# Two stacked graph-attention blocks: the drain of the last graph reordered over the engines

**Trace summary.** One profiled execution on the slowest core, in us unless ns is written; L12 is line 12 of the kernel. 1 busy time (PEld: TensorE's weight loads), 2 busy tenths in 40 slices (PEclk: granted clock), 3 DMA queues, 4 the chain that ended last, 5 costly groups with the idle time before them and its releaser, 6 DMA issues.

```text
span 857.6 us, 16865 instructions
## 1 busy us (share of the span) xinstructions
PE 825.1 (96%) x6179; PEld 779.1 (91%) x6179; DVE 661.5 (77%) x1767; ACT 561.3 (65%) x1215; POOL 357.2 (42%) x375
## 2 busy tenths in 40 slices
PE   8888979999999999999999999999999999999996
PEld 8887969999999999999999999999999899999884
DVE  5838788787878878787887878788787878868634
ACT  3645766667676766767676676767667676765643
POOL 1633534434354443435444343544444454433330
PEclk9999989999999999999999999999999999999999
DMA  6112120211311021121203112120211211010001
GB/s 227 50 50 62 51 62 2 87 50 51 86 50 63 26 88 49 51 87 51 63 25 88 50 50 86 51 62 25 88 50 50 87 50 62 2 38 26 1 26 50
DMA packets 40001, 48.77 MB, mean 57 GB/s; under 512 B 8032, under 2 KB 25328, under 8 KB 39920
## 3 DMA queue, kind: packets, MB, share of 16 engines
q1 hardware_dynamic: 39920, 47.69, 17.9%
HBM read 39.20 MB, written 8.49 MB: 56 GB/s over the span
## 4 chain that ended last, share of the span: by engine, by line
PE 68%; ACT 13%; DVE 8%; POOL 7%; issue 3%; DMA 0%; DVEq 0%; ACTq 0%
PE proj L1138 26%; PE sums L1172 21%; PE sums L1211 12%; POOL hT L415 4%; ACT hn L509 3%; ACT whole L485 3%; ACT hT L491 3%; PE rows L1155 2%; DVE elu L870 2%; ACT elu L515 2%; PE turn L1189 2%; POOL rstd L396 2%; PE turn L1260 1%; DVE prob L846 1%; PE rows L1147 1%
## 5 line engine op out<-in xcount | busy, mean ns | idle before, releaser
L846 DVE SCALAR_TENSOR_TENSOR prob<-rows,r,mask 128x512 f32<-128x512 f32 x320 | 223.8, 743 | 46.0 <-PE rows L1155 46.0
L1172 PE MATMUL sums<-y,prob 128*128 128x129 f32 x2048 | 246.7, 278 | 2.0 <-issue 1.5
L1172 PEld LDWEIGHTS sums<-y,prob 128*128 128x128 f32 x2048 | 238.9, 194 | 4.7 <-issue 2.1
L1138 PE MATMUL proj<-w,hT 128*128 128x264 f32 (+2 forms) x1152 | 157.7, 293 | 1.6 <-POOL hT L415 1.1
L1138 PEld LDWEIGHTS proj<-w,hT 128*128 128x128 f32 x1152 | 146.7, 192 | 3.6 <-POOL hT L415 1.3
L476 ACT COPY xl<-proj 128x258 f32<-128x258 f32 (+2 forms) x256 | 94.5, 374 | 76.4 <-PE proj L1138 73.2
L415 POOL TENSOR_TENSOR hT<-whole,hT 128x512 fp32r<-128x512 f32 x62 | 77.8, 1278 | 139.4 <-ACT hT L491 139.4
L415 POOL TENSOR_TENSOR h2T<-whole,h2T 128x512 fp32r<-128x512 f32 x64 | 82.2, 1284 | 109.4 <-ACT h2T L491 109.4
L1172 PE MATMUL sums<-xl,prob 128*128 128x257 f32 x512 | 114.0, 380 | 0.6 <-DVE z L862 0.6
L1211 PE MATMUL sums<-xl,prob 128*128 128x256 f32 x480 | 110.3, 378 | 0.0
L1172 PEld LDWEIGHTS sums<-xl,prob 128*128 128x128 f32 x512 | 95.8, 190 | 14.3 <-DVE z L862 0.8
(11 more groups left out here) (107 smaller groups left out, 1070.3 us busy)
## 6 DMA issues: line engine op xcount, KB each, us to landing
adj_in<-in_adj SPq DMA_DIRECT2D x16, 1024.0 KB, 5.1
reach_row<-reach_dram SPq DMA_DIRECT2D x47, 256.0 KB, 3.6
x_in<-in_x SPq DMA_DIRECT2D x16, 512.0 KB, 3.8
out_x<-o SPq DMA_DIRECT2D x15, 512.0 KB, 3.0
prob<-in_L_gnn_W SPq DMA_DIRECT2D x1, 512.0 KB, 4.6
xl<-in_L_gnn_W SPq DMA_DIRECT2D x1, 512.0 KB, 7.2
out_x<-prob SPq DMA_DIRECT2D x2, 256.0 KB, 2.2
xl<-in_L_gnn_W SPq DMA_DIRECT2D x1, 256.0 KB, 7.4
```

Source lines behind the costliest of these rows:

```text
L846: nc.vector.scalar_tensor_tensor(out=into[:, c, :], in0=rows_b[k][:], scalar=sc.r[:, c, i:i + 1], in1=mask[b.slot][:, c, :], op0=ALU.max, ...
L1138: last = nc.tensor.matmul(proj_b[b][:, 0:n], parts[a][:, k, c * P:(c + 1) * P], w[v][k], start=(k == 0 and a == 0 and v == 0), stop=(k == ...
L1172: last = nc.tensor.matmul(sums_b[k][:, j * n:(j + 1) * n], weight[:, c, d * P:(d + 1) * P], y(c), start=(c == 0), stop=(c == NC - 1))
```

**Old kernel.**

| | us |
|---|---|
| median of 3 runs | 864.82 |
| lowest, highest | 862.24, 865.13 |
| profiled execution, its own time | 859.38 |
| its span in the trace | 857.6 |

**Reference program.**

```python
h = relu(layernorm(x))
x = x + gat2(adj, h)               # per head: leaky(s_i + s_j), masked softmax, weighted sum, elu; then one wide head
h = relu(layernorm(x))             # "norm2" / "hn2"
Wh = h @ W                         # "proj3"
e = leaky((Wh @ a1)[:, :, None] + (Wh @ a2)[:, None, :])
e = where(adj > 0, e, -9e15)
attention = softmax(e, axis=1)     # over the rows i: its sum is a per-row factor of Wh ("scale3")
x = x + leaky(attention @ Wh)      # "sum3", "leaky_out", "add_out"
```

**Modification.**

- In step 16 the two halves of the last graph's second norm are split from PSUM: ScalarE writes the rounded half (`last_hi`), VectorE the lesser one (`last_lesser`). GpSimd takes no part in it.
- The `leaky_out` of graph 14's first half stands behind the last graph's normalisation on ScalarE.
- The third quarter of graph 14's third sum goes from step 17 to step 16, in place of 22 idle transposes; in step 17, 18 of them stand where 4 stood.
- In step 17 VectorE's exponent and weight passes alternate, and ScalarE runs two exponents, then the `leaky_out` of graph 14's second half, then feature scaling and the other two exponents in turn.

```diff
--- before.py
+++ after.py
@@ -106,9 +106,9 @@
 
     sum3 = [("sum3", a, s.late) for a in range(2)] if s.late else []
     if s.t == BATCHES:
-        spare = [("sum3", 0, s.tail)]
+        spare = [("sum3", a, s.tail) for a in range(2)]
     elif s.last:
-        spare = [("sum3", 1, graph(BATCHES - 2)), ("sum3", 0, s.tail), ("sum3", 1, s.tail)]
+        spare = [("sum3", a, s.tail) for a in range(2)]
     else:
         spare = []
     return (sum3 + uses(("head0", 2), ("sum2", NC))(s) + spare
@@ -453,7 +453,7 @@
                     rstd(s.back, 1, norm2)
                 if s.front:
                     lesser(s, "elu0", 0, h2T, 0)
-                if s.back:
+                if s.front and s.back:
                     for c in range(KC):
                         lesser(s, "hn2", c, norm2.T, c)
                 if s.t == BATCHES:
@@ -495,6 +495,12 @@
                 use, b = TURN.use(s, "hn1", k)
                 act.wait_ge(turn_full, use + 1)
                 nc.scalar.activation(norm1.T[0][:, k, :], turn_b[b][:], ACT.Relu, bias=0.0).then_inc(turn_free, 1)
+
+            def last_hi(s, k):
+
+                use, b = TURN.use(s, "hn2", k)
+                act.wait_ge(turn_full, use + 1)
+                nc.scalar.activation(norm2.T[0][:, k, :], turn_b[b][:], ACT.Relu, bias=0.0).then_inc(turn_free, 1)
 
             def score_exps(b, which, sc, low):
 
@@ -597,18 +603,18 @@
                     nc.scalar.activation(low_row[:], rows_b[b][:], ACT.Copy, scale=SLOPE).then_inc(low_row_made, 1)
                 if s.front:
                     proj1(s, 3)
-                if s.tail:
+                if s.tail and not s.last:
                     exps3(s, 0)
                 if s.t == 0:
                     normalise(s.after, 0, norm1, x_in[s.after.slot], range(NC // 2, NC))
-                if s.tail:
+                if s.tail and not s.last:
                     exps3(s, 1)
                     exps3(s, 2)
                 if s.back:
                     from_proj(s, "proj2", 0, xl2[:, 0, :])
                 if s.front:
                     score_exps(s.front, 0, sc1, y1[:, :, :, HEAD_DIM])
-                if s.tail:
+                if s.tail and not s.last:
                     exps3(s, 3)
                 if s.back:
                     from_proj(s, "proj2", 1, xl2[:, 1, :])
@@ -624,9 +630,13 @@
                     mask_turned(s, 0)
                     mask_turned(s, 1)
                 if s.last:
+                    exps3(s, 0)
+                    exps3(s, 1)
+                    leaky_out(graph(BATCHES - 2), 1)
                     for c in range(NC):
                         scale3(s, c)
-                    leaky_out(graph(BATCHES - 2), 1)
+                        if c + 2 < NC:
+                            exps3(s, c + 2)
                     leaky_out(s.tail, 0)
                     leaky_out(s.tail, 1)
                 if s.back:
@@ -649,8 +659,6 @@
                 if s.tail and not s.last:
                     for c in range(NC):
                         scale3(s, c)
-                if s.t == BATCHES:
-                    leaky_out(s.tail, 0)
                 if s.after and s.t != 0:
                     normalise(s.after, 0, norm1, x_in[s.after.slot], range(NC) if s.front else range(NC // 2, NC))
                 if s.front:
@@ -669,13 +677,18 @@
                     normalise(s.back, 1, norm2, xb[s.back.third], range(NC // 2))
                 if s.back:
                     normalise(s.back, 1, norm2, xb[s.back.third], range(NC // 2, NC))
+                if s.t == BATCHES:
+                    leaky_out(s.tail, 0)
                 if s.front:
                     turned_hi(s, "elu0", 0, h2T, 0)
                     elu_exp(1, SUMS.use(s, "head1", 1)[0])
                 if s.back:
                     for k in range(KC):
-                        turned_whole(s, "hn2", k, ACT.Relu, 0.0)
-                        turned_hi(s, "hn2", k, norm2.T, k)
+                        if s.t == BATCHES:
+                            last_hi(s, k)
+                        else:
+                            turned_whole(s, "hn2", k, ACT.Relu, 0.0)
+                            turned_hi(s, "hn2", k, norm2.T, k)
                 if s.front:
                     elu_exp(2, SUMS.use(s, "head2", 1)[0])
                     elu_turned(s, 1)
@@ -740,6 +753,14 @@
                 dve.wait_ge(turn_free, i + 1)
                 nc.vector.scalar_tensor_tensor(out=norm1.T[1][:, i, :], in0=turn_b[b][:], scalar=0.0,
                                                in1=norm1.T[0][:, i, :].bitcast(F32), op0=ALU.max, op1=ALU.subtract
+                                               ).then_inc(lo_made, 1)
+
+            def last_lesser(s, k):
+
+                use, b = TURN.use(s, "hn2", k)
+                dve.wait_ge(turn_free, use + 1)
+                nc.vector.scalar_tensor_tensor(out=norm2.T[1][:, k, :], in0=turn_b[b][:], scalar=0.0,
+                                               in1=norm2.T[0][:, k, :].bitcast(F32), op0=ALU.max, op1=ALU.subtract
                                                ).then_inc(lo_made, 1)
 
             def split_w1():
@@ -943,12 +964,14 @@
                         nc.vector.scalar_tensor_tensor(out=prob3[s.tail.slot][:, c, :], in0=low_row[:], scalar=low_col[:, c:c + 1],
                                                        in1=rows_b[k][:], op0=ALU.add, op1=ALU.max
                                                        ).then_inc(expo_made, 1)
+                        if s.last and 1 <= c < 3:
+                            weights3(s, c - 1)
                     nc.vector.engine_nop().then_inc(rows_free, 1)
                 if s.front:
                     peak(s, "1", 0, xl1[:, :, WIDE:WIDE + HEADS], sc1)
                 if s.t == 0:
                     own_edges(s)
-                if s.tail:
+                if s.tail and not s.last:
                     weights3(s, 0)
                     weights3(s, 1)
                 if s.front:
@@ -1013,6 +1036,8 @@
                                                        norm2.stats[:, c, 0:1], norm2.rstd[:, c:c + 1],
                                                        ALU.subtract, ALU.mult)
                     last.then_inc(hn_made[1], 1)
+                    for k in range(KC):
+                        last_lesser(s, k)
                 if s.front and s.back:
                     head_out(2, 0, SUMS.use(s, "head2", 0))
                     head_weights(s, 3, range(2, 4))
@@ -1295,9 +1320,8 @@
                 if s.late:
                     sum3(s.late, 3)
                 if s.last:
-                    sum3(graph(BATCHES - 2), 2)
                     sum3(graph(BATCHES - 2), 3)
-                    keep_busy(4)
+                    keep_busy(18)
                     last_sum3(s.tail)
                 if s.t == 0:
                     spread_q1(s, 1)
@@ -1328,7 +1352,7 @@
                 if s.back:
                     turn_nodes(s, s.back, "hn2", 1, norm2)
                 if s.t == BATCHES:
-                    keep_busy(22)
+                    sum3(s.tail, 2)
                 if s.front:
                     head(s, 3, 0)
                     turn_elu(s, s.front, 1)
```

**After the run.** Faster: a run takes 0.65% less time than it did.

The changed kernel takes 857.11 us (median of 10 runs, 854.58 to 858.05); ten runs of the kernel before, beside it, have a median of 862.61 us (859.5 to 865.13). The ratio is 0.9935, with a 95% interval of 0.9918 to 0.9952: 0.65% faster; the medians differ by 5.5 us. The forecast 859.9 us and its range, 857.6 to 862.2, lie above the measured time.

A forecast was written before the change was run, and what follows sets the result against it. TensorE (96% busy) was taken to bound the kernel, but a chain across the engines to set the end of the last 31 us. Gains 1.9 + 3.0 = 4.9 us from 864.8 gave 859.9 us, range 857.6 to 862.2.

The forecast's parts named there:

- 864.8 − 4.9 = 859.9 us: Whole kernel: the time before, 864.8 us, less the two gains of 1.9 and 3.0 us, gives 859.9 us.
- The first term: Last graph's second norm: splitting from PSUM, with the leaky output off its path, starts the projection at 831.9 instead of 833.8.
- The 0.3 us of the leaky output: Last graph's second norm: with the leaky output no longer ahead of the normalisation on ScalarE, 0.3 us goes.
- The second term: Last sum: with its bank free early, it runs 7.2 us unbroken and ends at 850.6 instead of 853.58, 3.0 us off.
- each ahead of TensorE's 1.8 us per chunk: Last sum: later chunks are ready near 844.6, 846.0 and 846.9, before TensorE needs them, so it never waits.
- The way to slower: Sparser end: granted clock falls to its lower level, the 7.2 us sum takes 14.5, giving 867.1 us; chance of slower 0.02.

**Why the forecast was right in its mechanism and wrong in its time.**

**The main cause of the outcome.** The kernel became 5.5 us faster (862.61 to 857.11, ratio 0.9935, 0.9918 to 0.9952) because the chain that ends the program lost two waits. Between the first matmul of the last graph's second-layer sum and the last leaky output, 37.36 us became 32.49. Of these 4.87 us, 2.18 come from the last norm: its halves are made straight from PSUM, one ScalarE and one VectorE pass each (the TensorE matmuls moved ahead of the projection end at the same moment, within 0.1 us), instead of two ScalarE passes each and 2.5 us of GpSimd, and a leaky output of ScalarE left its path (0.30 of the 2.18, measured with the norm split as before). The other 2.69 come from the last step, above all from freeing the bank of the last sum earlier: with only the other leaky output, the one that empties this bank, moved back behind the feature scaling, TensorE waited 3.24 us for it, and 2.93 us came back even when the slower clock of that run is taken out.

**"864.8 − 4.9 = 859.9 us": the failed step is the base.** The forecast took the median of three runs of the kernel before, 864.82, and subtracted the gain. Ten runs of the same kernel have a median of 862.61 and reach from 859.5 to 865.13; 862.6 − 4.9 is 857.7, inside the stated range and 0.6 us from the measured 857.11. Of the 2.8 us that the forecast was off, 2.2 are the base and 0.6 are the difference between a gain of 4.9 and one of 5.5. The spread follows the granted clock: runs of the kernel before, made beside the experiments, took 857.86 us at a mean clock of 0.993 and 865.32 at 0.982, and six of them at 0.986 took 862.29 to 862.91, where the changed kernel took 857.15 and 857.34 at 0.986. The sum of the gains was right in size, 4.9 forecast against 4.87 on the chain, but partly by luck: the first term was 0.28 too small and the second 0.31 too large; the level it was taken from was 2.2 us too high, and a range of 2.3 us to either side had no room for it.

**The first term, 1.9 us off the last norm.** It measured 2.18. The projection was expected to wait for the moved sum's eight matmuls (until 15.0 us from the first matmul of the second-layer sum) and not for the lesser halves (14.9). It started at 14.75 us, directly behind the matmuls and 0.05 us behind the second lesser half, which ended at 14.70: both waits ended 0.2 to 0.3 us sooner than reckoned. An estimate from these rows is that taking only one of them away would have moved the start by less than 0.1 us. The 0.3 us of the leaky output was right (0.30).

**The second term, 3.0 us off the last sum.** It measured 2.69. The first chunk of the sum started 3.27 us earlier than before, where the forecast's numbers make 2.8 (1.9 and 0.9); the sum was to run 7.2 us unbroken and took 7.71. A second step failed here, "each ahead of TensorE's 1.8 us per chunk", for the second chunk: the leaky output, moved up, also released GpSimd's addition, which ran during VectorE's second weights pass and stretched it from 0.74 to 1.48 us. TensorE then waited 0.33 us, and its matmuls took 7.39 us in two groups instead of 7.14 in one. With the addition held back until the passes were over, the pass took 0.74 us, the sum 7.14, and the stretch was 0.59 us shorter.

**The alternation of exponents and weights** was part of that sum and is worth little: without it the sum starts 1.20 us later but isn't interrupted, and the stretch is 0.64 us longer. With the bank late, it is worth nothing: 35.42 us with the slower clock taken out, against 35.19 with the passes in their old order and the wait filled with transposes.

**The way to slower, the clock at its lower level,** did not happen in the changed kernel: the granted clock was 1.00 through its last sum. It is real all the same. With the split from PSUM alone, and again with the leaky output late, the clock read 0.50 in a stretch of 2 us of the last sum, and 28 matmuls took 7.93 us instead of 6.31. The price was 1.6 us and not the 7.2 that was forecast, because the clock stood at its lower level for only a part of the sum. With the split alone and 14 idle transposes in the wait for the bank, the 28 matmuls took 6.31 us. That agrees with TensorE's idleness as the cause, but it isn't settled: the kernel before idled 1.09 and 1.90 us around its first four matmuls, nearly as the split alone did (1.29 and 1.90), and its clock stayed at 1.00.

**What stays open.** The medians differ by 5.5 us, the chain by 4.87; the interval of the ratio (4.1 to 7.1 us) holds both. Whether some executions of the kernel before lose the clock in their 1.9 us wait, as two experiments did, wasn't tried. No run puts the moved quarter of graph 14's sum back alone. By the rows it gains nothing by itself: with it moved, the gap filled and the last step in its old order, the stretch behind the projection's start is 20.45 us, against 20.43 before. But the early leaky output needs it: the bank that it reads was full at about 842.4 us, ahead of the leaky output's start at 843.46; an estimate with sixteen matmuls (3.62 us) in place of eight from 840.48 us on is 844.1.

**What to carry to other kernels.**

Lay two profiles on a common anchor ahead of the changed part before comparing them, and take the base of a forecast with the spread of its runs: here the median of three runs was off by 2.2 us, while the gain on the chain was right to 0.1, with two misses of 0.3 that cancelled. In a drain, ask first which PSUM bank the last sum waits for and which engine's queue holds its release: moving one instruction was worth more than reordering eight passes. When an instruction moves up, look at what it releases on the other engines, and at what then runs beside it.

**What the runs showed of the hardware.**

A VectorE pass with both tensors in SBUF was held by an addition on GpSimd: 1.48 us instead of 0.74 when it started 0.33 us after the addition. When the VectorE pass was first, the addition took longer instead, 1.79 us for 1.27; the next VectorE pass, which began while that addition still ran, took 1.55 us. This is the timeline of VectorE, then of GpSimd, with the exponent and weight passes not alternating:

```profile
842.00 0.75 DVE L908 SCALAR_TENSOR_TENSOR prob<-maskT,empty,prob 128x512 f32<-128x512 bf16 x1
...
842.87 1.55 DVE L908 SCALAR_TENSOR_TENSOR prob<-maskT,empty,prob 128x512 f32<-128x512 bf16 x1
```

```profile
842.08 1.79 POOL L422 TENSOR_TENSOR o<-o,xb 128x512 f32<-128x512 f32 x1 [9.79 <-ACT o L534]
```

Passes with one input in PSUM were not held: in the changed kernel the first lesser half, from 833.87 us, took 0.68 to 0.69 us while GpSimd's addition ran until 834.32, and so did the second, which began after it; the exponent pass from 843.81 took 0.73 us, though the other addition began at 844.12. The Trainium skill, page "SBUF — State Buffer", section "Who interferes with whom", says that a VectorE instruction with two SBUF inputs contends with a GpSimd instruction that reads SBUF, that one with at most one SBUF input outside the 2-port modes does not, and that the order of issue decides which of them waits. The traces agree with all three, by the numbers above.

The granted clock fell and came back within the last sum. With only the norm's split changed, and the last step in its old order, TensorE idled 1.29 us, ran four matmuls in 1.10 us and idled 1.90 us; the stretches of 2 us from 845.61 us on then read 0.77, 0.50, 0.88 and 1.00, with TensorE fully busy from 847.61 us on.
